# Residual kept without its mean across four normalised sub-layers, affines shared with GpSimd, a new instruction order

**Trace summary.** One profiled execution on the slowest core, in us unless ns is written; L12 is line 12 of the kernel. 1 busy time (PEld: TensorE's weight loads), 2 busy tenths in 40 slices (PEclk: granted clock), 3 DMA queues, 4 the chain that ended last, 5 costly groups with the idle time before them and its releaser, 6 DMA issues.

```text
span 664.8 us, 8682 instructions
## 1 busy us (share of the span) xinstructions
PE 590.7 (89%) x2345; PEld 354.2 (53%) x2345; DVE 547.8 (82%) x1708; ACT 546.8 (82%) x1070; POOL 382.4 (58%) x466
## 2 busy tenths in 40 slices
PE   3569999999999999899999999999988887877874
PEld 2236556556656655455555666655454454545463
DVE  7676686787778778988777896789989999999993
ACT  2958988999899899889999988979998888974341
POOL 6253457445663747753553586785654669485452
PEclk9959999999999999999999999999998998998896
DMA  9100000000000000000000000000000000000002
GB/s 269 53 0 2 0 1 20 1 28 1 0 21 0 1 29 0 0 5 0 1 1 0 0 1 2 0 2 0 1 0 1 0 1 15 2 16 17 16 1 63
DMA packets 13104, 9.64 MB, mean 15 GB/s; under 512 B 960, under 2 KB 11648, under 8 KB 13056
## 3 DMA queue, kind: packets, MB, share of 16 engines
q1 hardware_dynamic: 13056, 9.09, 4.6%
HBM read 6.99 MB, written 2.10 MB: 14 GB/s over the span
## 4 chain that ended last, share of the span: by engine, by line
PE 39%; ACT 24%; DVE 23%; POOL 6%; issue 6%; DMA 1%; SPq 1%; POOLq 0%; DVEq 0%; ACTq 0%
PE bank L933 10%; PE bank L870 5%; ACT L573 4%; PE bank L922 3%; PE bank L924 3%; PE bank L923 3%; ACT rT L544 3%; PE bank L898 3%; PE bank L905 3%; PE bank L888 3%; PE bank L1027 2%; DVE res L1213 2%; DVE qx L1517 2%; PE bank L893 2%; PE bank L1036 2%
## 5 line engine op out<-in xcount | busy, mean ns | idle before, releaser
L922 PE MATMUL bank<-x1h,w1h 128*128 128x512 f32 x128 | 85.4, 667 | 2.8 <-DVE x1l L1363 2.2
L332 POOL TENSOR_SCALAR ve<-mv 128x4 f32<-128x4 f32 x32 | 18.8, 589 | 88.7 <-DVE mv L1350 88.2
L933 PE MATMUL bank<-rT,iT 128*128 128x512 f32 x128 | 65.4, 592 | 0.0
L933 PE MATMUL bank<-hS,iT 128*128 128x512 f32 x128 | 65.3, 593 | 0.0
L1330 DVE BATCH_NORM_STATS2 st<-bank 128x6 f32<-128x128 f32 x128 | 28.4, 285 | 33.1 <-PE bank L870 33.1
L544 ACT ACTIVATE hS<-bank,vb_sb 128x512 f32<-128x512 f32 x64 | 44.0, 687 | 13.7 <-PE bank L924 13.5
L924 PE MATMUL bank<-x1h,w1l 128*128 128x512 f32 x128 | 50.7, 396 | 0.0
L923 PE MATMUL bank<-x1l,w1h 128*128 128x512 f32 x128 | 50.6, 395 | 0.0
L1090 PE MATMUL bank<-wguT,xT 128*128 128x352 f32 x128 | 45.1, 485 | 5.3 <-DVE res L1213 1.5
L544 ACT ACTIVATE rT<-bank,vb_sb 128x512 f32<-128x512 f32 x64 | 43.7, 687 | 1.5 <-PE bank L924 1.4
L315 POOL TENSOR_TENSOR r<-a,xT 128x512 f32<-128x512 f32 x16 | 20.5, 1280 | 37.2 <-ACT a L540 37.1
(11 more groups left out here) (275 smaller groups left out, 1882.0 us busy)
## 6 DMA issues: line engine op xcount, KB each, us to landing
res<-in_x SPq DMA_DIRECT2D x8, 256.0 KB, 4.4
iT<-in_w SPq DMA_DIRECT2D x8, 256.0 KB, 3.1
out_x<-res SPq DMA_DIRECT2D x8, 256.0 KB, 2.3
iT<-in_wa SPq DMA_DIRECT2D x4, 193.5 KB, 3.2
q_sb<-in_q SPq DMA_DIRECT2D x2, 256.0 KB, 4.8
s_sb<-in_s SPq DMA_DIRECT2D x2, 256.0 KB, 5.5
iT<-in_wo SPq DMA_DIRECT2D x4, 64.0 KB, 1.8
wgu_sb<-in_wgu SPq DMA_DIRECT2D x2, 128.0 KB, 4.7
```

The costliest lines, as they stand in the source:

```text
L922: pe.matmul(bank[c % 2][:], hi, x1h[n % 2][:], start=True, stop=False)
L933: mm = pe.matmul(bank[2][:], w2s[n // NB % 2][:, c * P:(c + 1) * P], hq4[c][:], start=(c == 0), stop=(c == K - 1))
```

**Timings so far.**

| what | value |
|---|---|
| time, median of 3 runs | 667.6 us (665.61 to 668.19) |
| profiled execution: its own time | 666.63 us |
| profiled execution: its span | 664.8 us |
| TensorE matmul busy | 590.7 us (89%) |
| VectorE busy | 547.8 us (82%) |
| ScalarE busy | 546.8 us (82%) |
| GpSimd busy | 382.4 us (58%) |
| TensorE busy from 50 to 400 us | 343.05 of 350 us |
| VectorE, ScalarE, TensorE busy from 450 to 500 us | 46.37, 47.61 and 47.28 of 50 us |
| VectorE, TensorE busy from 600 to 640 us | 39.12 and 31.65 of 40 us |
| mean granted TensorE clock | 0.969 |

**Reference program.**

```python
x = x + _layernorm(_L0_attn_ref(_layernorm(x), ...))   # 4 blocks: linear attention, gelu, LN, MLP 128-512-128, LN
x = x + _layernorm(_L0_ffn_ref(_layernorm(x), ...))    # LN, 128-512 dequantised, silu, 512-128, half-residual
x = x + _layernorm(_L1_attn_ref(_layernorm(x), ...))   # r and i gates, decay, linear scan over tokens
x = x + _layernorm(_L1_ffn_ref(_layernorm(x), ...))    # FP4 quantised gate/up 128-352, silu, down 352-128
```

**Patch.** Once the first normalisation has read a row, GpSimd adds the negative mean to `res` (`center_res`). The three squares and the affines in between then need no offset, and the offset products `off1` to `off3` go. Before the last addition GpSimd puts the mean back (`restore_res`). GpSimd also gets a form of the affine of its own, for 18 of the 24 cases; VectorE keeps two and ScalarE four. Lifts, rescales, magic numbers, copies and statistics are dealt out anew among the engines. `keep_busy` goes, and its bank is used like the others. The orders are new on all engines: the first steps, which a loop over slots had laid out, are written out as well. The first weights are loaded after input row 3 and not after row 1.

```diff
-            off1, off2, off3 = (sb(f"off{k}", [P, NB, C]) for k in range(3))
@@ sync
                 if b == 1:
                     sp.dma_start(was[0], wa[0]).then_inc(wa_in[0], 16)
+                if b == 3:
                     sp.dma_start(w1s, w1[0]).then_inc(s["w1_in"], 16)
...
@@ gpsimd
             def inv_2(n, summed):
                 pool.wait_ge(s["sq2_done"], n + 1)
-                step(rsqrt(ve_2[:, n, :], rs_2[:, n, :], *mean_sq(n, acc2, mv_2, summed), EPS))
-                pool.tensor_tensor(off2[:, n, :], nmu0[:, n, :], rs_2[:, n, :], ALU.mult).then_inc(s["off2_done"], 1)
+                rsqrt(ve_2[:, n, :], rs_2[:, n, :], *mean_sq(n, acc2, mv_2, summed), EPS).then_inc(s["gain2_done"], 1)
...
+            def over(ap):
+                return ap.unsqueeze(2).broadcast_to([P, C, P])
+
+            def center_res(n):
+                pool.wait_ge(s["norm_done"], n + 1)
+                pool.wait_ge(s["mu0_done"], n + 1)
+                pool.tensor_tensor(tok(row(res, n)), tok(row(res, n)), over(nmu0[:, n, :]), ALU.add)\
+                    .then_inc(s["res_centered"], 1)
+
+            def restore_res(n):
+                pool.wait_ge(s["x_normed"], n + 1)
+                pool.tensor_tensor(tok(row(res, n)), tok(row(res, n)), over(nmu0[:, n, :]), ALU.subtract)\
+                    .then_inc(s["res_whole"], 1)
+
+            def affine(n, dst, gain, done):
+                pool.tensor_tensor(tok(dst), tok(row(res, n)), over(gain[:, n, :]), ALU.mult).then_inc(s[done], 1)
...
@@ scalar
-                    bias = 0.0 if off is None else off[:, n, c:c + 1]
-                    last = act.activation(row(xT, n)[:, o], src[:, o], ACT.Square, bias=bias, accum_out=acc[:, n, c:c + 1])
+                    last = act.activation(row(xT, n)[:, o], src[:, o], ACT.Square, accum_out=acc[:, n, c:c + 1])
...
-                    last = act.activation(dst[:, o], row(res, n)[:, o], ACT.Identity, bias=off[:, n, c:c + 1],
-                                          scale=gain[:, n, c:c + 1])
+                    last = act.activation(dst[:, o], row(res, n)[:, o], ACT.Identity, scale=gain[:, n, c:c + 1])
...
@@ tensor
-            def keep_busy(times):
-                for _ in range(times):
-                    pe.matmul(bank[7][:], ident[:], w1f[:], start=True, stop=True)
...
-            gate_up(2, 3, hb_done=10, xT_ready=7); turn_s(4, r_done=6); gate_r(6, sg_done=12); down_o(0, i_done=6)
-            keep_busy(6); turn_hq(1, 0, s_added=5); turn_q(3, r_done=7); turn_hq(1, 1, hb_done=12)
...
@@ vector
-                    last = dve.tensor_scalar(dst[:, o], row(res, n)[:, o], gain[:, n, c:c + 1], off[:, n, c:c + 1],
-                                             ALU.mult, ALU.add)
+                    last = dve.tensor_scalar(dst[:, o], row(res, n)[:, o], gain[:, n, c:c + 1], None, ALU.mult)
...
-            lift_h(1, hs_done=1); inv_d(7, SUM); rescale_x(3); inv_s(4, VAR); rescale_h(1); inv_2(7, SUM)
+            inv_d(7, SUM); inv_2(6, SUM); center_e(6); inv_2(7, SUM); center_e(7); inv_s(5, SUM); lift_h(2)
+            inv_3(5, SUM); center_x(5); restore_res(4); inv_o(0, SUM); lift_x(5, xs_done=5); rescale_x(5, xq_done=5)
...
```

More of the change, by code:

```diff
@@ L39 @@
 LAST = STEPS - NB
[L40 to L54, removed]
+B_A = (6, 4, 6, 7, 5, 1, 0, 7)
+B_H = (4, 0, 0, 1, 6, 1, 1, 3)
+B_F = ((4, 1, 4, 0), (7, 5, 1, 7), (5, 7, 7, 7), (2, 5, 2, 0), (3, 0, 6, 5), (2, 7, 1, 1), (0, 6, 1, 6), (5, 3, 1, 5))
+B_Z = (0, 5, 2, 3, 5, 4, 2, 3)
+B_Y = (5, 5, 7, 3, 7, 4, 2, 3)
+B_E = (4, 2, 6, 7, 5, 1, 4, 4)
+B_R = (7, 2, 1, 3, 5, 1, 0, 4)
+B_I = (6, 0, 5, 4, 3, 3, 6, 5)
+B_S = (2, 6, 4, 5, 4, 5, 0, 5)
+B_Q = (2, 2, 1, 4, 6, 7, 1, 1)
+B_G = ((6, 3, 6, 6), (2, 3, 1, 2), (1, 7, 0, 1), (1, 7, 5, 7), (6, 7, 4, 2), (3, 0, 7, 5), (0, 2, 4, 2), (3, 6, 7, 0))
+B_U = ((2, 4, 1, 5), (0, 4, 2, 6), (0, 4, 7, 2), (4, 0, 6, 3), (3, 0, 3, 6), (2, 1, 0, 2), (7, 1, 0, 6), (0, 2, 1, 6))
+B_T = ((0, 7, 5), (1, 3, 2), (6, 7, 5), (0, 7, 6), (1, 2, 6), (3, 1, 3), (6, 1, 6), (1, 4, 1))
+B_O = (1, 4, 3, 5, 4, 3, 6, 1)
+B_W = (4, 1, 7)
 B_V = 4
@@ L381, in slot @@
                 at(sum1, 2 * t - 12)
-            for t in range(-4, 16):
+            inv_in(0); inv_in(1); inv_in(2); inv_in(3); inv_in(4); inv_in(5); sum1(0); sum1(1); inv1(0); inv1(1)
+            inv_in(6); round1(0); inv_in(7); round1(1); sum1(2); sum1(3); inv1(2); inv1(3); sum2(0); round1(2)
+            round1(3); inv2(0); sum1(4); sum2(1); sum1(5); inv1(4); inv1(5); inv2(1); round1(4); sum2(2); inv2(2)
+            round1(5); sum1(6)
+            for t in range(10, 17):
                 slot(t)
@@ L433, in inv_o, with center_h, center_e, center_x @@
                 rsqrt(veo[:, n, :], rso[:, n, :], *mean_sq(n, acco, mvo, summed), EPS).then_inc(s["rso_ready"], 1)
+            def over(ap):
[11 more added lines that the diff above has]
+                pool.tensor_tensor(tok(dst), tok(row(res, n)), over(gain[:, n, :]), ALU.mult).then_inc(s[done], 1)
+            def center_h(n, **by):
+                pool.wait_ge(s["nn_done"], n + 1)
+                after(pool, by)
+                affine(n, row(xT, n), rsg, "hp_done")
+            def center_e(n, **by):
+                pool.wait_ge(s["gain2_done"], n + 1)
+                need(pool, "e_turned", n - 1)
+                after(pool, by)
+                affine(n, xe[n % 2], rs_2, "e_normed")
+            def center_x(n, **by):
+                pool.wait_ge(s["gain3_done"], n + 1)
+                need(pool, "qx_done", n - 1)
+                if n < 2:
+                    pool.wait_ge(s["out1_done" if n == 0 else "out2_done"], STEPS - 1)
+                after(pool, by)
+                affine(n, xc[n % 2], rs_3, "x_normed")
             def lift_x(n, **by):
@@ L470, in _ @@
[L470 to L474, removed]
@@ new lines, in _ @@
+            sum1(30); inv_a(0, VAR); sum1(31); inv1(30); inv2(27); inv_a(1, SUM); sum2(28); round1(30); inv1(31)
+            inv_a(2, SUM); inv2(28); gain_h(0, VAR); round1(31); center_h(0); sum2(29); gain_h(1, VAR)
+            ratio_h(0, VAR); inv2(29); sum2(30); inv_a(3, SUM); inv_a(4, VAR); gain_h(2, SUM); inv2(30)
+            inv_a(5, SUM); ratio_h(1, VAR); gain_h(3, SUM); sum2(31); center_h(3, hp_done=3); gain_h(4, SUM)
+            inv_d(0, VAR); center_h(4); ratio_h(2, SUM); inv_2(0, VAR); inv2(31); ratio_h(3, SUM); inv_d(1, VAR)
@@ new lines, in _ @@
+            gain_h(5, VAR); inv_a(6, SUM); inv_2(1, VAR); center_e(1, e_normed=1); center_h(5); ratio_h(4, SUM)
+            gain_h(6, VAR); inv_d(2, VAR); center_h(6); inv_a(7, SUM); inv_2(2, VAR); inv_s(0, VAR); center_e(2)
+            inv_d(3, SUM); inv_3(0, VAR); center_x(0); inv_2(3, SUM); center_e(3); inv_s(1, SUM); ratio_h(5, VAR)
+            inv_d(4, VAR); inv_3(1, VAR); center_x(1); restore_res(0); inv_2(4, SUM); center_e(4)
+            lift_x(1, xs_done=1); ratio_h(6, VAR); gain_h(7, SUM); rescale_x(1, xq_done=1); center_h(7)
@@ new lines, in _ @@
+            inv_d(5, SUM); inv_s(2, SUM); inv_s(3, SUM); rescale_h(0); inv_3(2, SUM); center_x(2); inv_2(5, SUM)
+            inv_s(4, SUM); lift_x(2); rescale_x(2); inv_3(3, SUM); inv_3(4, SUM); center_x(4, x_normed=4)
+            center_e(5); ratio_h(7, SUM); restore_res(3); lift_h(1, hs_done=1); inv_d(6, SUM); rescale_h(1)
+            inv_d(7, SUM); inv_2(6, SUM); center_e(6); inv_2(7, SUM); center_e(7); inv_s(5, SUM); lift_h(2)
+            inv_3(5, SUM); center_x(5); restore_res(4); inv_o(0, SUM); lift_x(5, xs_done=5); rescale_x(5, xq_done=5)
@@ L848, in _ @@
-            silu_table(); tanh_i(4); square_s(3); silu_y(7, 3); square2(6); silu_g(2, 0); magic_h(1, hm_done=1)
-            square3(3); copy_e(5); silu_g(2, 1); copy_z(7); copy_e(6); silu_g(2, 2); center_x(3, x_normed=3)
-            tanh_r(5); tanh_i(5); silu_g(2, 3); square_d(7); tanh_r(6); exp_table(0); decay(5); decay(6); decay2(5)
-            rest_r(5); log_r(5); decay2(6); root_r(5); square2(7); square3(4); square_o(0); copy_h(1, 0, t_ready=3)
-            center_e(7, e_normed=7); copy_q(3); square_s(5, sts_ready=5); center_x(4); copy_e(7); silu_table()
@@ L853, in _ @@
-            tanh_i(6); silu_g(3, 0); square3(5); tanh_r(7); tanh_i(7); rest_r(6); silu_g(3, 1)
-            copy_h(1, 2, t_ready=5); silu_g(3, 2); center_x(5); silu_g(3, 3); exp_table(0); log_r(6); decay(7)
-            root_r(6); decay2(7); copy_h(2, 0); rest_r(7); log_r(7); square_o(1); copy_q(4); root_r(7); square_s(6)
-            copy_h(2, 1); silu_table(); silu_g(4, 0); square3(6); silu_g(4, 1); square_s(7); silu_g(4, 2)
-            center_x(6); copy_h(2, 2); silu_g(4, 3); square3(7); copy_q(5); square_o(2); copy_h(3, 0); silu_g(5, 0)
@@ L858, in _ @@
-            center_x(7); silu_g(5, 1); copy_h(3, 1); copy_h(3, 2); magic_h(4, hm_done=4); silu_g(5, 2); copy_q(6)
-            silu_g(5, 3); square_o(3); copy_h(4, 0); copy_h(4, 1); silu_g(6, 0); silu_g(6, 1); magic_h(5)
-            copy_h(4, 2); silu_g(6, 2); silu_g(6, 3); copy_q(7); copy_h(5, 0); copy_h(5, 1); silu_g(7, 0)
```

(124 more changed lines are left out.)

342 lines of the change are left out of this document (165 added, 177 removed).

**Predicted.** The prediction took TensorE as the limit to about 450 us and VectorE from there to 640 us. Gains of 9 us late and 2 us at the start gave 667.6 - 11 = 656.6; it predicted 656.5 us, between 645 and 668.

**Effect.** The kernel now needs 2.7% less time.

The changed kernel takes 649.9 us (median of 4 runs, 647.85 to 650.46) against 667.9 us before: the ratio is 0.9732, with a 95% interval from 0.9701 to 0.9764. It is 18.0 us faster.

What follows compares the result with a forecast made beforehand.

Steps and rivals of the forecast that it cites:

- Faster, 656.5 us, between 645 and 668: Whole kernel: the changed kernel is faster, chance 0.76, against 0.12 for the same time and 0.12 for slower.
- The start, taken at 2 us: First blocks, where TensorE was busy 14.0 of 25 us at a clock of 0.66: their new order gives 2 us more.
- TensorE is the limit up to 450 us: Up to about 450 us: TensorE sets the time, and the change removes nothing there.
- VectorE bounds the late stage: From 450 to 640 us: VectorE, busy 48.2 and 47.4 of 50 us in two stretches, is the limit.
- Sixteen microseconds taken from VectorE, 9 kept: Late stage: VectorE loses center_e (10.0 us), center_x (3.3) and two center_h (2.6); dependencies and the unchanged tail eat part.
- The other work dealt out, put as level within 2 us: VectorE, late stage: losing magic_h, copy_h and statistics balances taking over lifts and rescales, within 2 us.
- GpSimd's price: GpSimd: eighteen affines at 1.06 us each, sixteen additions at about the same, eight before the late stage; stays below VectorE.
- The strongest way to a slower time: GpSimd's 1 us steps delay statistics while TensorE's clock sinks: 10 us more waits, about 673 us; slower has chance 0.12.
- The other half of that way: Late stage: without the fillers (30 matmuls, 15.2 us) the TensorE clock sinks.

**Why the prediction was right in its direction, and which terms it mis-sized.**

The main cause is double. About half of the gain is made at the start, in the first 60 us, by the order of the first steps: the kernel before with that order alone took 657.8 us, 9.3 us less, and in the changed kernel the late stage begins 8.0 us sooner. The other half is made in the late stage, from VectorE's last subtraction for the 32 steps to the end, which fell from 259.7 to 251.5 us. Of these 8.2 us, 4.7 (5.3 by the ratios to the kernel before) come from eleven affines that moved from VectorE to GpSimd, in an order that is made for it. The move alone did not do that: in the old order the kernel took 670.9 us, 3.8 us more than before. With the new order and the eleven affines back on VectorE the late stage took 256.4 us.

- **Faster, 656.5 us, between 645 and 668.** It is faster and in the range, but 6.6 us lower than the likeliest case, which took the gain at 11 us; it is 18.0.
- **The start, taken at 2 us: this term was mis-sized.** It is 9.3 us with the new start alone and 8.0 us in the changed kernel. The forecast held that TensorE is the limit up to 450 us and that the change removes nothing there, and this step failed. It saw that TensorE was busy only 14.0 of the 25 us from 25 to 50 us, at a clock of 0.66, and still put down 2 us. TensorE stood idle for 11 of the 25 us. It ran part of the rest at the lower clock: 0.50, the level of 1.2 GHz, from 36 to 48 us, after it had been busy 2.2 and 1.8 of 4 us in the stretches that begin at 24 and 28 us. The new order raised its busy time there to 19.4 us and the mean clock to 0.76. The middle of the kernel, where TensorE was busy 343 of 350 us, then passes such a lead on unchanged: it was 7.64 us at step 8 and 8.03 us at step 23. The order on the engines does it: the kernel before with that order, but with its own order of the loads, still took 659.1 us.
- **VectorE bounds the late stage.** Right for the largest part. With eleven affines put back on VectorE the time rose by 4.7 us and its busy time by 4.2 us; with those eleven cut down to one feature in 128 the time fell by 6.6 us and VectorE's busy time by 7.9 us. But in the kernel before, the chain that ended last runs through ScalarE from 455.5 to 485 us, which the forecast did not see. With VectorE as busy as before (230.7 and 230.5 us) the new lists still made the late stage 3.3 us shorter.
- **Sixteen microseconds taken from VectorE, 9 kept.** The late stage is 8.2 us shorter, close to 9, but not for the reason given, dependencies and the tail; that the size agrees is luck. VectorE's affines did fall by 16.9 us, from 18.6 to 1.7 us of busy time, and its whole busy time by 4.0 us only; the other 4.2 us of the gain are idle time. Most of the difference is two terms. The other work dealt out, put as level within 2 us, is an estimated 3.6 us more, in part work on blocks and weights that now falls into this stage. And the forecast counted GpSimd's time as time beside VectorE's: the lengthening of VectorE's other instructions by GpSimd rose from an estimated 11.6 to 18.9 us. Both estimates take the lower quartile of like instructions in the traces of the eight kernels as the usual length.
- **The collisions were there before.** With the affines, VectorE's lengthening is an estimated 15.0 us before the change and 18.9 us after. Two short scale steps had taken 609 and 603 ns on the mean and now take 297 and 178, which gives back 5.9 us; the product that opens the FP4 rounding went from 1618 to 1928 ns, the scan from 1221 to 1577 ns, the smaller product from 684 to 987 ns. The eleven affines that VectorE had before cost 11.3 us on VectorE and still 6.6 us on GpSimd, so that the move gains 4.7 us of them. With them cut down the scan took 1220 ns again, the product still 1928 ns.
- **The rule behind that.** The Trainium skill, page "SBUF — State Buffer", section "Who interferes with whom", states that a VectorE instruction with two inputs in SBUF contends with a GpSimd instruction that reads SBUF, and that one with at most one does not, outside VectorE's two-port modes. The trace agrees on the first two: the scaled sum of two SBUF tiles `res<-s_sb` has pieces of up to 1129 ns where the median is 342, and the one that reads a PSUM bank stays at 340 ns on the mean. The short scale steps have one SBUF input and were lengthened too, one of them to 1.38 us; that is the exception if they run in a two-port mode, which the trace does not show. By the same section the shared ports are an exclusive lock, and the order of issue decides who blocks; the affine of 2.42 us and the scan of 2.05 us behind it, against 1.04 and 1.22 us undisturbed, agree.
- **GpSimd's price.** Its eighteen affines were put at 1.06 us each and took 22.1 us, 1.23 us each. The additions of the mean were put at about the same, and the eight of the late stage took 1.64 us each on the mean. GpSimd stayed below VectorE, as forecast (180.8 and 226.5 us in the late stage).
- **The strongest way to a slower time, GpSimd delaying the statistics behind its affines.** It was real, and in the changed kernel, with its new lists, it stayed away. With VectorE's fourteen affines moved in the old order the kernel took 670.9 us, 3.8 us slower than before: VectorE was busy 11.1 us less in the late stage and waited 12.0 us more, and its waits for the inverse roots of two sub-layers rose from 4.3 to 10.9 us. In the changed kernel these two waits are 2.0 us. The price that the forecast gave this way does not add up: 10 us of waits against a gain of 11 us would end at 666.6 us and not at 673.
- **The fillers.** The other half of that way, the clock without its fillers, did not count: without them the kernel before took 667.9 us against 667.1, with the clock at 0.80 in place of 0.97 in one stretch. In the changed kernel, where the clock is 0.90 in that stretch, fillers were not tried.

What stays open is how the rest of the late gain, about 3 us, is split among the eighth bank, the squares without offset, ScalarE's load (13.1 us less in the late stage) and the new distribution of lifts, magic numbers and statistics. They were not tried one by one.

**What to carry to other kernels.**

Price work moved from VectorE to GpSimd with what it does to VectorE's instructions that read two SBUF tiles: of the 11.3 us that eleven affines cost on VectorE, 6.6 us came back, and in an order that was not made for the move everything came back and more. Look at the start of a pipeline when a stage without slack follows: a lead of 7.6 us at step 8 was still there, 8.0 us, at the last step. Look at who sets the end before paying to hold TensorE's clock up: in the kernel before it sank to 0.80 in a stretch at no cost.

**What the runs showed of the hardware that was not expected.**

VectorE's busy time holds waits: with not one of its instructions removed, cutting eleven GpSimd affines down to one feature in 128 lowered it by 7.9 us. An engine that looks full at 48 of 50 us can be waiting for GpSimd in part of that time. GpSimd's affine of 128x512 took 1.04 us undisturbed. VectorE, with four pieces of 278 ns that overlap, is busy 0.87 us for the same (1.7 us for two), so that GpSimd is only about a fifth slower here; the rest of its price lay in the collisions.
